# A conditioned two-layer block on 8 Trainium2 cores: the first norm's gain on VectorE, key weights during the weight stream, mixer products signalled by chunk

## Chip, cores and metric

One Trainium2 chip, all 8 NeuronCores. Each core runs the same program on its own 16 of the 128 sequences (1,024 tokens of 256 features); the cores exchange nothing. The metric is the device time of the slowest core, in microseconds. TensorE multiplies matrices into PSUM, VectorE and ScalarE do elementwise work and empty PSUM, GpSimd does a little elementwise work, and SyncE (SP) issues the DMAs. Each engine runs its own queue in order and waits on semaphores.

## What is computed

A low-rank mixer whose weights depend on a condition vector, then an attention and MLP layer with FiLM (a scale and a shift per sequence and feature):

```
h  = gelu(layernorm(cond) @ W1 + b1)              # 16 x 256 per core
a1, bb1, a2, bb2 = split(h @ W2 + b2, 4)          # W2: 256 x 8192, each part 256 x 8 per sequence
x1 = x + ((gelu((x @ a1) @ bb1)) @ a2) @ bb2      # the mixer
h1 = rmsnorm(x1, norm1_w) * (1 + scale1) + shift1 # scale1, shift1 = split(cond @ film1_w + film1_b)
Q, K, V = h1 @ q_w + q_b, h1 @ k_w + k_b, h1 @ v_w + v_b
x2 = x1 + softmax(Q K^T / 16) V @ proj_w + proj_b # per sequence of 64 tokens
h2 = rmsnorm(x2, norm2_w) * (1 + scale2) + shift2
out = x2 + gelu(h2 @ mlp_w1 + mlp_b1) @ mlp_w2 + mlp_b2
```

All data are float32. The attention and MLP products are made from two parts of each operand (a float32r cast, "high", and the remainder, "low"), three matmuls each.

## The kernel before

Features lie on partitions (`KT` = 2 halves of 128), tokens in `NCH` = 4 chunks of 256. Nothing is scheduled by a tool: the order on each engine is the order in which its block calls the functions, written out by hand.

**Stream.** One SP queue brings 14 MB. W2 comes in pieces: quarters m = 0, 1, 2 (a1, bb1, a2) of four pieces each (L375), then the last quarter (bb2) as three pieces and two half pieces (L384, L386); x stands behind quarter 0. Behind the last piece come the first FiLM weights (`film_raw`, L387), the query and key weights (`qk_sb`, L388), the value and projection weights (L389), and the MLP weights with the second FiLM weights (L391 to L393). TensorE turns each piece into a factor as it lands (`factor`, L989; `last_factor`, L1003). Between these stand the mixer's own products: `to_rank`, `from_rank` and, for the last product, `from_rank_half(0)` and `from_rank_half(1)` (L1064), each over the four chunks with one signal (`z_mm[1]`) behind the fourth. `keep_busy` (L1211) is a matmul of ones into an unused bank, there for TensorE's clock.

**End of the mixer.** TensorE's queue is `order_half(1)`, `film_products(0)` (L1077, which waits for the FiLM weights), `from_rank_half(1)`, `film_transpose(0)` (L1083), `score_weights` (L950: q_w k_w^T into `g_ps`, for keys and queries in one product), `mean_square(0, 0)` (L1092), `mean_square(0, 1)` (L1096), then bias products (L973), `value_weights`, `bias_transpose` (L980), the second FiLM products and `keys(0)` (L1106). VectorE's `mixed(c, h)` (L706) adds x to half h of chunk c and gives `x1`. ScalarE squares `x1` (`square`, L503), empties `g_ps` (`g_evacuate`, L467) and makes 1/rms (`inv_rms`, L509, L512) from the mean square.

**First norm.** `gain(f, c)` on GpSimd (L437) multiplies x1 by the scale (norm weight and FiLM), for f = 0 (first norm) as soon as the chunk's x1 and the FiLM values are there, for f = 1 (second norm) behind the attention's residual. VectorE then does `norm_film(n, c)`: times 1/rms (L720), plus the shift (L723); then `high_h1` (L736, the cast) and `low_h1` (L745, the remainder), on which the keys and values wait. `square_sum` (L714) adds the two halves of a square, and `g_low` (L727) makes the low part of the key weights.

**Attention and entry to the MLP.** VectorE's queue runs chunk by chunk: norm, cast, row maxima (L759 to L768), `normalize` (L775), `attended(c)` (L784: the residual, x2), the second norm, and `high_h2`, `low_h2` (L741, L749). TensorE's first MLP product, `up(0)` (L911), waits for `low_h2(1)`. From there to the end no line of the change takes part.

Of the kernel before, what the change touches and what calls it, by code (L numbers as in the profile page):

```python
# [29 lines left out]
KT = D // P  # L30
# [23 lines left out]
def build_program(nc):  # L54
# [21 lines left out]
    with ctx:  # L76
# [132 lines left out]
        g_ps, vp_ps = ps_q[2], ps_q[3]  # L209
# [3 lines left out]
        turned_ps = [ps[:, 0:D] for ps in (ps_c[NCH - 1], ps_c[0])]  # L213
        y_ps = ps_c[NCH - 2][:, 0:C]
# [77 lines left out]
        x1_done = sem("x1_done")  # L292
        sq_done = [sem(f"sq{n}_done") for n in range(2)]
# [77 lines left out]
        def _(sp):  # L371
            for m in range(3):
# [8 lines left out]
                if m == 0:  # L381
                    sp.dma_start(x_t[:, :, :, :], x_d).then_inc(x_in, 16)
            for n in range(3):
                sp.dma_start(last_rows(n // KT, n % KT), w2c_pairs_d[n]).then_inc(pairs_in[n], 16)  # L384
# [3 lines left out]
            sp.dma_start(qk_sb[:, :, :, :], qk_d).then_inc(qk_in, 16)  # L388
# [19 lines left out]
        def _(pool):  # L408
# [20 lines left out]
            def gain(f, c):  # L429

                if f == 0:
                    pool.wait_ge(x1_done, c + 1)
                else:
                    pool.wait_ge(x2_done, KT * (c + 1))
                pool.wait_ge(film_done[f], 1)
                to = (h1, h2)[f][c]
                pool.tensor_tensor(per_seq(to), per_seq(x1[c]), of_film(f, 0, c), ALU.mult).then_inc(gain_done[f], 1)  # L437
# [4 lines left out]
            for f in range(2):  # L442
                for c in range(NCH):
                    gain(f, c)
# [3 lines left out]
        def _(act):  # L448
# [44 lines left out]

            def square(n, c):
# [10 lines left out]
            def inv_rms(n, c):  # L505
# [3 lines left out]
                act.activation(rstd[n][c % 2][:, :], ps_c[c][:, 0:C], ACT.Ln, bias=eps_rms[:, :],  # L509
# [47 lines left out]
            factor_evacuate(0)  # L557
            factor_evacuate(1)
# [7 lines left out]
            factor_half(1)  # L566
            ordered_half(1)
            square(0, 0)
            square(0, 1)
            g_evacuate()  # L570
# [61 lines left out]
        def _(dve):  # L632
# [69 lines left out]
            def mixed(c, h):  # L702

                dve.wait_ge(z_mm[1], h + 1)
# [4 lines left out]
            def square_sum(n, c):  # L709
                dve.wait_ge(sq_done[n], c + 1)  # L710
                if c >= BY_HALVES[n] + 2:
                    dve.wait_ge(ms_mm[n], c - 1)
                s = sq[n][c % 2]
                dve.tensor_tensor(row[n][c % 2][:, :], s[:, 0, :], s[:, 1, :], ALU.add).then_inc(row_done[n], 1)  # L714

# [105 lines left out]
            own_rows(0)  # L821
            a_evacuate(1)
# [6 lines left out]
            make_film(0)  # L829
            mixed(2, 1)  # L830
            mixed(3, 1)
            square_sum(0, 1)
            g_low()
# [538 lines left out]
```

## Time and profile before

| What | us |
|---|---|
| Median of 3 runs (lowest, highest) | 121.66 (121.27, 121.91) |
| The profiled execution's own time | 122.77 |
| Its span: slowest core, fastest core | 121.0, 119.0 |
| Busy on the slowest core (core 6): TensorE, VectorE, ScalarE, GpSimd | 104.0, 65.9, 56.4, 12.9 |
| Chain that ended last: TensorE, DMA, VectorE | 66%, 14%, 9% |

The span is the time from a core's first to its last instruction; the profiled execution's time stands 1.77 us above the span of its slowest core. Busy shares are means over stages with different limits: DMA engines are full up to about 45 us, VectorE is busy nearly all of 45 to 72 us, TensorE from there to the end. The granted TensorE clock is 1.000 of full speed (2.4 GHz) on five cores over the whole span; on cores 3, 6 and 7 the mean is 0.972 to 0.986, since it falls to one half (1.2 GHz) for some microseconds of the stream.

### The profile page before, as it was taken

The numbers are of one execution on the slowest core, as the hardware profiler recorded it, in microseconds if no ns is written. First come the engines' busy times: TensorE is split into PE (matmuls) and PEld (weight loads), VectorE is DVE, ScalarE is ACT, GpSimd is POOL, SyncE is SP. The second block draws the span as 40 slices with busy tenths as digits, with TensorE's granted clock in tenths as the row PEclk, the third lists the DMA queues.
The fourth block names the chain that finished last, engine by engine and source line by source line (L and its number), as shares of the span: only waits on it lengthen the run. The fifth ranks groups of instructions, "written<-read, shape, count | busy, mean of one in ns | idle before, by whom it ended". The sixth has DMA issues, their size and how long they took to land.

```text
span 121.0 us, 2055 instructions; the slowest of 8 cores (119.0 to 121.0 us)
## 1 busy us (share of the span) xinstructions
PE 104.0 (86%) x774; PEld 78.4 (65%) x774; DVE 65.9 (55%) x149; ACT 56.4 (47%) x122; POOL 12.9 (11%) x28
## 2 busy tenths in 40 slices
PE   0049968499889997999999799999999999999890
PEld 0047523144566755999987788788888888888580
DVE  0162011000114789999899999785398468302861
ACT  4052010014622498878887549787993055002400
POOL 7000000000003292000044000240000000000000
PEclk9999999955899999999999999999999999999999
DMA  2999999999999992000000000000000130000004
GB/s 60 291 264 303 316 356 299 340 320 356 322 326 324 324 336 104 5 3 0 5 0 0 0 0 0 5 0 0 0 0 0 50 129 3 0 0 0 0 0 173
DMA packets 4377, 15.17 MB, mean 125 GB/s; under 512 B 504, under 2 KB 776, under 8 KB 3984
## 3 DMA queue, kind: packets, MB, share of 16 engines
q1 hardware_dynamic: 4368, 15.04, 38.8%
q8 instruction: 6, 0.10, 0.3%
q14 instruction: 3, 0.02, 0.1%
HBM read 13.99 MB, written 1.05 MB: 124 GB/s over the span
## 4 chain that ended last, share of the span: by engine, by line
PE 66%; DMA 14%; DVE 9%; SPq 4%; ACT 2%; issue 2%; DVEq 0%
DMA stream<-cond_w 14%; PE ps_q L911 7%; PE ps_q L912 7%; PE ps_q L913 7%; PE ps_c L911 6%; PE ps_c L912 6%; PE ps_c L913 6%; PE ps_c L1106 4%; DVE stream L723 4%; PE ps_q L989 3%; SPq L375 3%; PE ps_c L1153 2%; DVE stream L720 2%; PE ps_q L1003 2%; PE ps_c L1044 2%
## 5 line engine op out<-in xcount | busy, mean ns | idle before, releaser
L554 ACT ACTIVATE x_sb<-ps_q,head_sb 128x512 f32<-128x512 f32 x16 | 11.0, 689 | 16.5 <-PE ps_q L913 16.5
L794 DVE TENSOR_TENSOR gelu_lo<-x_sb,gelu_hi 128x512 fp32r<-128x512 f32 x16 | 11.8, 739 | 3.7 <-ACT x_sb L554 2.9
L911 PE MATMUL ps_c<-gelu_hi,w_hi 128*128 128x512 f32 (+1 forms) x34 | 12.9, 380 | 0.7 <-DVE gelu_lo L794 0.7
L437 POOL TENSOR_TENSOR stream<-stream,film_sb 128x512 f32<-128x512 f32 x8 | 9.6, 1214 | 32.7 <-DVE stream L784 30.4
L911 PE MATMUL ps_q<-h_hi,w_hi 128*128 128x512 f32 x32 | 13.0, 405 | 0.0
L912 PE MATMUL ps_c<-gelu_hi,w_lo 128*128 128x512 f32 (+1 forms) x34 | 12.8, 377 | 0.0
L913 PE MATMUL ps_c<-gelu_lo,w_hi 128*128 128x512 f32 (+1 forms) x34 | 12.8, 377 | 0.0
L912 PE MATMUL ps_q<-h_hi,w_lo 128*128 128x512 f32 x32 | 12.5, 390 | 0.0
L913 PE MATMUL ps_q<-h_lo,w_hi 128*128 128x512 f32 x32 | 12.5, 390 | 0.0
L989 PE MATMUL ps_q<-stream,hid 128*32 128x256 f32 x96 | 9.6, 531 | 2.0 <-DMA stream<-cond_w 2.0
L677 DVE COPY a_sb<-ps_c 128x256 f32<-128x256 f32 x2 | 0.8, 424 | 17.9 <-PE ps_c L1016 17.9
L791 DVE CAST gelu_hi<-x_sb 128x512 fp32r<-128x512 f32 x8 | 3.4, 428 | 9.1 <-ACT x_sb L554 7.6
L911 PEld LDWEIGHTS ps_c<-gelu_hi,w_hi 128*128 128x128 f32 x34 | 6.4, 188 | 2.3 <-DVE gelu_lo L794 1.1
L723 DVE TENSOR_TENSOR stream<-stream,film_sb 128x512 f32<-128x512 f32 x8 | 7.7, 964 | 0.3
L989 PEld LDWEIGHTS ps_q<-stream,hid 128*32 128x32 f32 x96 | 3.1, 138 | 6.8 <-issue 3.5
L720 DVE TENSOR_TENSOR stream<-stream,rstd 128x512 f32<-128x512 f32 x8 | 6.0, 752 | 2.2 <-ACT rstd L512 2.2
L913 PEld LDWEIGHTS ps_c<-gelu_lo,w_hi 128*128 128x128 f32 x34 | 6.4, 188 | 1.2
L912 PEld LDWEIGHTS ps_c<-gelu_hi,w_lo 128*128 128x128 f32 x34 | 6.4, 188 | 1.2
L911 PEld LDWEIGHTS ps_q<-h_hi,w_hi 128*128 128x128 f32 x32 | 6.0, 188 | 1.3
L913 PEld LDWEIGHTS ps_q<-h_lo,w_hi 128*128 128x128 f32 x32 | 6.0, 188 | 1.3
L912 PEld LDWEIGHTS ps_q<-h_hi,w_lo 128*128 128x128 f32 x32 | 6.0, 188 | 1.1
L919 PE MATMUL ps_q<-ident,cond_n 16*128 16x16 f32 x2 | 0.4, 258 | 6.9 <-DVE cond_n L639 6.9
(156 smaller groups left out, 208.2 us busy)
## 6 DMA issues: line engine op xcount, KB each, us to landing
stream<-cond_w SPq DMA_DIRECT2D x15, 512.0 KB, 16.6
stream<-mlp_w SPq DMA_DIRECT2D x2, 1024.0 KB, 19.8
x_sb<-x_t SPq DMA_DIRECT2D x1, 1024.0 KB, 12.6
film_raw<-film SPq DMA_DIRECT2D x2, 512.0 KB, 19.1
out_t<-gz SPq DMA_DIRECT2D x3, 256.0 KB, 2.2
stream<-cond_w SPq DMA_DIRECT2D x2, 256.0 KB, 18.6
qk_sb<-qk_t SPq DMA_DIRECT2D x1, 512.0 KB, 18.7
vp_in_sb<-v_t_proj SPq DMA_DIRECT2D x1, 512.0 KB, 20.2
```

The costliest lines, as they stand in the source:

```text
L375: sp.dma_start(w2c_sb(m)[:, k, odd].rearrange("p g d -> p (g d)"), w2c_d[m, k, odd]).then_inc(w2c_in[m][k][odd], 16)
L437: pool.tensor_tensor(per_seq(to), per_seq(x1[c]), of_film(f, 0, c), ALU.mult).then_inc(gain_done[f], 1)
L554: act.activation(gelu_f[:, n % UR, :], u_slot[n % UR][:, :], ACT.Gelu, bias=cols["mlp_b1"][:, j:j + 1]).then_inc(gelu_done, 1)
L720: dve.tensor_tensor(h, h, rstd[n][c % 2][:, :].unsqueeze(1).broadcast_to([P, KT, C]), ALU.mult).then_inc(scaled[n], 1)
L723: dve.tensor_tensor(per_seq(h), per_seq(h), of_film(n, 1, c), ALU.add).then_inc(h_done[n], 1)
L791: dve.tensor_copy(gelu_hi[:, n % UR, :], gelu_f[:, n % UR, :]).then_inc(gelu_hi_done, 1)
L794: dve.tensor_tensor(gelu_lo[:, n % UR, :], gelu_f[:, n % UR, :], f32(gelu_hi[:, n % UR, :]), ALU.subtract).then_inc(gelu_lo_done, 1)
L911: pe.matmul(outp, w_hi, r_hi, start=start, stop=False)
L912: pe.matmul(outp, w_lo, r_hi, start=False, stop=False)
L913: return pe.matmul(outp, w_hi, r_lo, start=False, stop=stop)
L989: last = pe.matmul(factor_ps[m][32 * g:32 * g + 32, :], hid[:, k, odd, :], w2c_sb(m)[:, k, odd, g, :], start=False, stop=ends)
L1106: pe.matmul(half(ps_c[c], e), g[:, k, e * P:(e + 1) * P], hi[:, k, :], start=(k == 0 and g is g_hi), stop=False)
```

## The change

1. **Key weights in the stream.** The DMA of `qk_sb` moves from behind the FiLM weights to right behind x, ahead of W2's quarters 1, 2 and 3. `score_weights` moves from behind `film_transpose(0)` to ahead of the products of quarter 1, into another bank (`ps_c[1]`). `g_evacuate` (ScalarE) and `g_low` (VectorE) move up with it. `from_rank` now waits for `g_low`, as it overwrites that bank.
2. **Gain on VectorE.** The four gains of the first norm go from GpSimd to VectorE, each shortly ahead of its `norm_film(0, c)` (the first one ahead of `square_sum(0, 1)`). Those of the second norm stay on GpSimd.
3. **Signals by chunk.** `from_rank_half(1)` signals after each chunk; `mixed(c, 1)` waits for its own chunk.
4. **Half squares ahead.** Of chunks 0 and 1 the first half of x1 is squared as soon as it is there, the second half after `mixed(c, 1)`; chunk 0's mean square is made in two parts, one on each side of `film_transpose(0)`, in a bank of its own (`ps_q[2]`).
5. Five more `keep_busy` matmuls stand in the stream.

On TensorE, from the mixer's input product (x_sb, a_sb) to the factor pieces of quarter 2; `stream,hid` is a factor piece's product, `ones_f` is `keep_busy`, `qk_sb` is `score_weights`. Before:

```order
L1029 MATMUL ps_c<-x_sb,a_sb 32x256 x8
L930 MATMUL ps_q<-b_sb,sel 128x256
L989 MATMUL ps_q<-stream,hid 32x256 x16
L1036 MATMUL ps_c<-b_rows,chunk_order 128x256
L989 MATMUL ps_q<-stream,hid 32x256 x4
L1044 MATMUL ps_c<-y_sb,b_sb 128x256 x8
L989 MATMUL ps_q<-stream,hid 32x256 x8
```

After:

```order
L1047 MATMUL ps_c<-x_sb,a_sb 32x256 x8
L949 MATMUL ps_q<-b_sb,sel 128x256
L969 MATMUL ps_c<-qk_sb 128x256 x4
L1007 MATMUL ps_q<-stream,hid 32x256 x16
L1240 MATMUL ps_q<-ones_f 128x128 x2
L1054 MATMUL ps_c<-b_rows,chunk_order 128x256
L1007 MATMUL ps_q<-stream,hid 32x256 x4
L1063 MATMUL ps_c<-y_sb,b_sb 128x256 x8
L1007 MATMUL ps_q<-stream,hid 32x256 x4
```

The key weights' four products stand ahead of quarter 1's sixteen, and `keep_busy` fills part of the place behind them.

On TensorE, from the FiLM products to the bias products, before:

```order
L1077 MATMUL ps_q<-film_raw,head_sb 32x128 x8
L1064 MATMUL ps_c<-y_sb,b_sb 128x256 x4
L1083 MATMUL ps_q<-ident,film_rows 128x128
L950 MATMUL ps_q<-qk_sb 128x256 x4
L1092 MATMUL ps_c<-sq_0,ones_f 128x256 x2
L1096 MATMUL ps_c<-row_1,ones_f 128x256
```

After:

```order
L1099 MATMUL ps_q<-film_raw,head_sb 32x128 x8
L1083 MATMUL ps_c<-y_sb,b_sb 128x256 x4
L1110 MATMUL ps_q<-sq_0,ones_f 128x256
L1105 MATMUL ps_q<-ident,film_rows 128x128
L1114 MATMUL ps_q<-sq_0,ones_f 128x256
L1127 MATMUL ps_c<-row_1,ones_f 128x256
```

The key weights are gone from between the FiLM transpose and the mean square; the FiLM products still stand ahead of the mixer's last product.

On VectorE, from making the FiLM values (film_add, film_mul) to the first cast (h_hi), before:

```order
L699 TENSOR_TENSOR film_sb<-film_sb,film_mul 128x64
L706 TENSOR_TENSOR stream<-ps_c,x_sb 128x256 x2
L714 TENSOR_TENSOR row_1<-sq_1 128x256
L727 SCALAR_TENSOR_TENSOR g_lo<-ps_q,g_hi 128x512
L720 TENSOR_TENSOR stream<-stream,rstd_0 128x512
L723 TENSOR_TENSOR stream<-stream,film_sb 128x512
L673 COPY bias_rows<-ps_q 96x256
L736 CAST h_hi<-stream 128x2x256
```

After:

```order
L707 TENSOR_TENSOR film_sb<-film_sb,film_mul 128x64
L729 TENSOR_TENSOR stream<-stream,film_sb 128x512
L724 TENSOR_TENSOR row_1<-sq_1 128x256
L714 TENSOR_TENSOR stream<-ps_c,x_sb 128x256 x2
L735 TENSOR_TENSOR stream<-stream,rstd_0 128x512
L738 TENSOR_TENSOR stream<-stream,film_sb 128x512
L681 COPY bias_rows<-ps_q 96x256
L751 CAST h_hi<-stream 128x2x256
```

`g_low` has left this place, and the gain (L729) has come in; the other three gains stand ahead of the next three norms in the same way.

The diff, its core:

```diff
-        g_ps, vp_ps = ps_q[2], ps_q[3]
+        g_ps, vp_ps = ps_c[1], ps_q[3]
...
         turned_ps = [ps[:, 0:D] for ps in (ps_c[NCH - 1], ps_c[0])]
+        def square_ps(n, c):
+            return ps_q[2][:, 0:C] if (n, c) == (0, 0) else ps_c[c][:, 0:C]
+
         y_ps = ps_c[NCH - 2][:, 0:C]
...
                     sp.dma_start(x_t[:, :, :, :], x_d).then_inc(x_in, 16)
+                    sp.dma_start(qk_sb[:, :, :, :], qk_d).then_inc(qk_in, 16)
             for n in range(3):
...
             sp.dma_start(film_raw[0][:, :, :], film_d[0]).then_inc(film_in[0], 16)
-            sp.dma_start(qk_sb[:, :, :, :], qk_d).then_inc(qk_in, 16)
             sp.dma_start(vp_in_sb[:, :, :, :], vp_d).then_inc(vp_in, 16)
...
-            def gain(f, c):
-
-                if f == 0:
-                    pool.wait_ge(x1_done, c + 1)
-                else:
-                    pool.wait_ge(x2_done, KT * (c + 1))
-                pool.wait_ge(film_done[f], 1)
-                to = (h1, h2)[f][c]
-                pool.tensor_tensor(per_seq(to), per_seq(x1[c]), of_film(f, 0, c), ALU.mult).then_inc(gain_done[f], 1)
+            def gain(c):
+                pool.wait_ge(x2_done, KT * (c + 1))
+                pool.wait_ge(film_done[1], 1)
+                pool.tensor_tensor(per_seq(h2[c]), per_seq(x1[c]), of_film(1, 0, c), ALU.mult).then_inc(gain_done[1], 1)
...
                 pool.memset(pt_sb[c][:, :, :], 0.0).then_inc(pt_cleared, 1)
-            for f in range(2):
-                for c in range(NCH):
-                    gain(f, c)
+            for c in range(NCH):
+                gain(c)
...
+
+            def first_half_square(c):
+                act.wait_ge(x1_half, c + 1)
+                act.activation(sq[0][c][:, 0, :], x1[c][:, 0, :], ACT.Square).then_inc(sq_half, 1)
+
+            def second_half_square(c):
+                act.wait_ge(x1_done, c + 1)
+                act.activation(sq[0][c][:, 1, :], x1[c][:, 1, :], ACT.Square).then_inc(sq_done[0], 1)
...
             factor_evacuate(0)
+            g_evacuate()
             factor_evacuate(1)
...
             factor_half(1)
+            first_half_square(0)
             ordered_half(1)
-            square(0, 0)
-            square(0, 1)
-            g_evacuate()
+            first_half_square(1)
+            second_half_square(0)
+            second_half_square(1)
             inv_rms(0, 0)
...
-                dve.wait_ge(z_mm[1], h + 1)
+                dve.wait_ge(z_mm[1], h * (c + 1) + 1)
                 dve.wait_ge(x_in, 16)
...
                 dve.tensor_tensor(row[n][c % 2][:, :], s[:, 0, :], s[:, 1, :], ALU.add).then_inc(row_done[n], 1)
+
+            def gain(c):
+                dve.wait_ge(x1_done, c + 1)
+                dve.wait_ge(film_done[0], 1)
+                dve.tensor_tensor(per_seq(h1[c]), per_seq(x1[c]), of_film(0, 0, c), ALU.mult).then_inc(gain_done[0], 1)
...
             own_rows(0)
+            g_low()
             a_evacuate(1)
...
             make_film(0)
+            gain(0)
+            square_sum(0, 1)
             mixed(2, 1)
             mixed(3, 1)
-            square_sum(0, 1)
-            g_low()
             norm_film(0, 0)
...
             film_evacuate(1)
+            gain(1)
             square_sum(0, 2)
...
             row_max(0)
+            gain(2)
             norm_film(0, 2)
...
             attended(0)
+            gain(3)
             norm_film(0, 3)
...
                 pe.wait_ge(qk_in, 16)
-                pe.wait_ge(factor_out, 3)
                 fused_product(g_ps, wq_t, wk_t, g_mm)
...
                 pe.wait_ge(y_done, 1)
+                pe.wait_ge(g_lo_done, 1)
                 for d in range(KT):
...
                                      start=True, stop=True)
-                last.then_inc(z_mm[1], 1)
+                    if h == 1:
+                        last.then_inc(z_mm[1], 1)
+                if h == 0:
+                    last.then_inc(z_mm[1], 1)
...
+
+            def mean_square_first():
+
+                pe.wait_ge(sq_half, 1)
+                pe.matmul(square_ps(0, 0), ones_f[:, :], sq[0][0][:, 0, :], start=True, stop=False)
+
+            def mean_square_second():
+                pe.wait_ge(sq_done[0], 1)
+                pe.matmul(square_ps(0, 0), ones_f[:, :], sq[0][0][:, 1, :], start=False, stop=True).then_inc(ms_mm[0], 1)
...
             factor_open(2)
+            score_weights()
             for k in range(KT):
...
                     factor(1, k, odd)
+            pe.wait_ge(const_done, 1)
+            keep_busy(2)
             order_b()
...
             factor(2, 0, 1)
+            keep_busy(1)
             factor(2, 1, 0)
...
             factor(2, 1, 1)
+            keep_busy(2)
             a_transpose(1)
-            pe.wait_ge(const_done, 1)
             keep_busy(2)
...
             from_rank_half(1)
+            mean_square_first()
             film_transpose(0)
-            score_weights()
-            mean_square(0, 0)
+            mean_square_second()
             mean_square(0, 1)
...
```

## Rows read from the trace of the kernel before

**Rows 1.** Timeline, TensorE, end of the mixer, core 6, then core 1 (start us, us, what, idle)

```profile
core 6 of [0, 1, 2, 3, 4, 5, 6, 7], span 121.0 us
39.49 0.71 PE L1064 MATMUL ps_c<-y_sb,b_sb 32*128 32x256 f32 x8
core 1 of [0, 1, 2, 3, 4, 5, 6, 7], span 120.5 us
38.52 0.65 PE L1077 MATMUL ps_q<-film_raw,head_sb 128*32 128x128 f32 x16 [0.99 <-DMA film_raw<-film]
39.10 0.71 PE L1064 MATMUL ps_c<-y_sb,b_sb 32*128 32x256 f32 x8
```

**Rows 2.** SP's issues of film and qk on core 1, each with its time to landing

```profile
19.60 1.05 SPq L387 DMA_DIRECT2D film_raw<-film  x1
DMA to landing us min/median/max: 18.9/18.9/18.9
20.70 1.87 SPq L388 DMA_DIRECT2D qk_sb<-qk_t  x1
DMA to landing us min/median/max: 19.1/19.1/19.1
```

**Rows 3.** The same for core 6

```profile
18.96 1.52 SPq L387 DMA_DIRECT2D film_raw<-film  x1
DMA to landing us min/median/max: 18.5/18.5/18.5
20.52 0.64 SPq L388 DMA_DIRECT2D qk_sb<-qk_t  x1
DMA to landing us min/median/max: 18.7/18.7/18.7
```

**Rows 4.** Windows, core 6: length, PE PEld DVE ACT POOL busy, PEclk, DMA, GB/s

```profile
24.00:28.00 4.00, 3.56 (x22) 1.93 (x26) 0.00 (x0) 0.77 (x2) 0.00 (x0) 0.51 1.04 329
```

**Rows 5.** Timeline, VectorE, core 6: the three operations beside GpSimd, then alone

```profile
42.00 0.90 DVE L714 TENSOR_TENSOR row<-sq 128x256 f32<-128x256 f32 x1
44.12 1.23 DVE L720 TENSOR_TENSOR stream<-stream,rstd 128x512 f32<-128x512 f32 x1 [0.57 <-ACT rstd L512]
45.38 1.42 DVE L723 TENSOR_TENSOR stream<-stream,film_sb 128x512 f32<-128x512 f32 x1
49.24 0.41 DVE L714 TENSOR_TENSOR row<-sq 128x256 f32<-128x256 f32 x1
49.57 0.68 DVE L720 TENSOR_TENSOR stream<-stream,rstd 128x512 f32<-128x512 f32 x1
50.28 0.69 DVE L723 TENSOR_TENSOR stream<-stream,film_sb 128x512 f32<-128x512 f32 x1
```

**Rows 6.** Timeline, GpSimd, core 6: its four gains at the first norm

```profile
41.57 4.67 POOL L437 TENSOR_TENSOR stream<-stream,film_sb 128x512 f32<-128x512 f32 x4 [2.33 <-DVE film_sb L699]
```

**Rows 7.** Timeline, core 6, from the mixer's end to the first cast: VectorE, then TensorE

```profile
47.05 0.41 DVE L736 CAST h_hi<-stream 128x512 fp32r<-128x512 f32 x1
40.30 1.89 PE L950 MATMUL ps_q<-qk_sb 128*128 128x256 f32 x8
43.58 0.41 PE L973 MATMUL ps_q<-qk_sb,bias_cols 128*32 128x256 f32 x2
47.19 0.39 PE L980 MATMUL ps_q<-ident,bias_rows 96*128 96x96 f32 x2 [0.62 <-DVE bias_rows L673]
48.07 0.39 PE L1106 MATMUL ps_c<-h_hi,g_hi 128*128 128x256 f32 x1
```

**Rows 8.** Timeline, core 6, later: VectorE's second cast to the last, TensorE's first MLP product

```profile
51.01 0.43 DVE L736 CAST h_hi<-stream 128x512 fp32r<-128x512 f32 x1
59.34 0.88 DVE L784 SCALAR_TENSOR_TENSOR stream<-ps_c,att_bias,stream 128x256 f32<-128x256 f32 x2 [0.46 <-PE ps_c L1153]
70.17 0.69 DVE L749 TENSOR_TENSOR h_lo<-stream,h_hi 128x512 fp32r<-128x512 f32 x1
70.91 0.50 PE L911 MATMUL ps_q<-h_hi,w_hi 128*128 128x512 f32 x1
```

More of the change, by code:

```diff
@@ L292, in build_program @@
         x1_done = sem("x1_done")
+        sq_half = sem("sq_half_done")
         sq_done = [sem(f"sq{n}_done") for n in range(2)]
@@ L508, in inv_rms @@
                     act.wait_ge(scaled[n], c - 1)
-                act.activation(rstd[n][c % 2][:, :], ps_c[c][:, 0:C], ACT.Ln, bias=eps_rms[:, :],
+                act.activation(rstd[n][c % 2][:, :], square_ps(n, c), ACT.Ln, bias=eps_rms[:, :],
                                scale=1.0 / D).then_inc(ln_row[n], 1)
@@ L710, in square_sum @@
                 dve.wait_ge(sq_done[n], c + 1)
+                if (n, c) == (0, 1):
+                    dve.wait_ge(sq_half, 2)
                 if c >= BY_HALVES[n] + 2:
@@ L1120, in values @@
                     pe.wait_ge(film_done[0], 1)
-                if c == 1:
-                    pe.wait_ge(g_lo_done, 1)
                 hi, lo = in_pair(h_hi, c), in_pair(h_lo, c)
```

## Prediction

> **What bounds the kernel now.** I read the cores first, then TensorE's timeline up to the mixer's end, the DMA issues with their landings, and VectorE's and TensorE's timelines from there to the MLP. Call X the moment at which `from_rank_half(1)`, the mixer's last product, starts. On core 6, the slowest, X is 39.49 and the span 121.0; on core 1 X is 39.10 and the span 120.5 [rows 1]. So 81.5 and 81.4 us follow on X, and whoever starts X last sets the time. The question falls in two: what the change does to X, and what it does to the 81.5.
>
> X hangs on the DMA queue. On core 1 TensorE stood 0.99 us waiting for the FiLM weights, began their products at 38.52 and X at 39.10 [rows 1]; the weights landed at 19.60 + 18.9 = 38.50 [rows 2], so X comes 0.60 after that landing. On core 6 they landed at 18.96 + 18.5 = 37.46 [rows 3], which would give X = 38.06; X was 1.43 later because the granted clock was 0.51 (1.2 GHz) between 24 and 28 us and TensorE fell behind the queue [rows 4]. The DMA share of that stretch is 1.04: the queue has no gap into which a transfer could be moved.
>
> Behind X, VectorE is the tight engine. The first cast comes at 47.05, X + 7.56 [rows 7]. From `attended(0)` at 59.34, for which it waited 0.46 on TensorE, to `low_h2(1)`, which ends at 70.17 + 0.69 = 70.86, it has work throughout, and `up(0)` starts at 70.91, X + 31.42 [rows 8].
>
> **The key weights' DMA.** It moves ahead of the last 6.3 MB of W2 and of the FiLM weights, which now wait for its 512 KB. The bytes ahead of and including the FiLM weights are then those that before ended with the key weights, so the FiLM weights land when the key weights did: on core 1 at 20.70 + 19.1 = 39.80 [rows 2], on core 6 at 20.52 + 18.7 = 39.22 [rows 3]. That is 1.30 and 1.76 later. The last W2 pieces move by as much and still land ahead of the FiLM weights, so they add nothing. What lies behind (value, MLP weights) keeps its place. With the same 0.60, X becomes 40.40 on core 1 and 39.82 on core 6. The latest X goes from 39.49 to 40.40: **+0.91**. On core 6 alone it would be +0.33, since there the later landing takes up TensorE's lag.
>
> **The key weights' product.** 1.89 us of TensorE leave the place right behind X [rows 7] and enter the stream ahead of quarter 1. There they cost nothing as long as TensorE still waits on the queue at quarter 1's last pieces, which land 1.3 to 1.8 us later than now; if the cover is gone, the cost is at most the 1.89, and it is TensorE's lag of the first rival. The new wait of `from_rank` on `g_low` has the four pieces of quarter 1 (over 5 us of the queue) as cover.
>
> **Behind X, from the first cast back.** GpSimd's four gains run from 41.57 to 46.24 [rows 6]. Beside them VectorE's sum takes 0.90 where it takes 0.41 alone, the product with 1/rms 1.23 for 0.68, the shift 1.42 for 0.69 [rows 5]: 0.49 + 0.55 + 0.73 = 1.77 are given back. `g_low` leaves (0.69, as the row of the shift for the same size, PSUM as a source not being shown to differ), and a wait of 0.57 on ScalarE goes [rows 5], because the mean square no longer stands behind the key weights. The signal by chunk brings `mixed(0, 1)` forward by about three quarters of the product's 0.71 [rows 1], some 0.5. In comes the first gain, 0.69 by the shift's row (the same operands and size) [rows 5]. Sum: 1.77 + 0.69 + 0.57 + 0.5 − 0.69 = 2.8 at most. But TensorE now makes the FiLM transpose behind a half mean square (about 0.4 by the add of the same 256 columns, as nearest row), and VectorE stands for it: **about 2.1 to 2.4** earlier at the first cast, X + 5.3.
>
> **TensorE takes half of it back.** `keys(0)` stands behind bias products, value weights, a transpose and the second FiLM products: 43.58 to 48.07, 4.49 us, of which 0.62 is a wait for VectorE that goes [rows 7], so 3.87. These start behind chunk 1's mean square, which needs VectorE's `square_sum(0, 1)`; that now stands behind film values and the first gain, and ends about X + 2.9 (a copy 0.3, two adds of 0.4, the transpose's wait and two small film operations 0.9, all estimates at or below twice the 0.41 row of 256 columns; the gain 0.69, the sum 0.41). With 0.7 for the mean square (the mixer's product of [rows 1] as nearest row) `keys(0)` comes at X + 7.5 instead of 48.07 − 39.49 = 8.58: **1.1 earlier**. VectorE's own next work (bias vectors, the values' low part, the copy of the second FiLM rows) waits for the same TensorE run, so its lead shrinks to 1.1 as well.
>
> **The other three gains eat the rest.** The second stands ahead of `norm_film(0, 1)`: VectorE issues such an operation in 0.6 to 0.7 (49.57 to 50.28 is one step [rows 5]). I count 0.65. The second cast, at 51.01 or X + 11.52 before [rows 8], then comes only about 0.9 earlier (the wait for the second FiLM copy, which gave way to the gain, covers part of it); the third gain leaves about 0.2 to 0.3 by chunk 0's `normalize`. TensorE keeps up to 0.65 of its lead to the first attention product, because VectorE's 0.46 of waiting ahead of `attended(0)` [rows 8] is slack that is used up. So `attended(0)` comes about 0.65 earlier, and the fourth gain, right behind it, takes 0.65. From there VectorE's run of 11.52 us is unchanged: `up(0)` at X + 31.4, **a change of 0.0**. Bounds: if the third and fourth gain fell wholly into waits, the lead of 0.9 would stay, −0.9; if the lead at `attended(0)` were lost and the fourth gain paid twice, once for itself and once more for the gain of the second norm that GpSimd starts there (0.73 by the shift's row), +0.7. I take 0.0, since each step above has its row.
>
> On that last meeting the Trainium skill, page SBUF — State Buffer, section "Who interferes with whom", says that a VectorE instruction with two SBUF inputs and a GpSimd instruction that reads SBUF lock each other out for the whole of the earlier one. By it a full GpSimd gain, 1.17 (4.67 for four), would be paid where the row shows 0.73, and the sum would be 0.4 higher; the row decides.
>
> **The sum.** Profiled execution 122.77 + 0.91 + 0.0 = 123.7. The profiled execution is 1.11 above the median of the timed runs; I carry the difference over: 121.66 + 0.91 = **122.6**.
>
> **Rivals.** *The low clock comes back.* TensorE still idles between the pieces of the stream, and core 6's lag of 1.43 [rows 1, 3, 4] would stand on the later landing: X = 39.82 + 1.43 = 41.25, 1.76 above 39.49, so 123.4. For it: the later pieces leave the same gaps. Against: the key weights' product and five more `keep_busy` fill part of them. The Trainium skill, page TensorE: Matmul & The Clock Gate, section "HAM oscillation — how this bites in real kernels", tells that a matmul loop whose work per piece is shorter than its wait for the next goes back to the lower clock; by that rule this rival holds.
>
> *The lead outlives the landing (not slower).* If VectorE's third and fourth gain fall into waits, 0.9 stays. Against the shift of 0.33 that a core like 6 pays, this gives 121.66 + 0.33 − 0.9 = 121.1; it decides where the lead at `up(0)` is above the shift of the latest X. For it: the shift is small wherever a lagging core set the time. Against: core 1 shows no lag, and VectorE shows no waits behind 59.34.
>
> *Even.* The latest X moves by 0.33 to 0.9 and 0.3 to 0.5 of the lead stays: 121.9.
>
> *The change does not do what it says:* GpSimd's gains might not have been what slowed VectorE. Then 1.77 are not given back and the lead at the first cast is 0.4 instead of 2.1; the fourth gain and the third then cost: 122.6 + 0.7 = 123.3. The rows alone and beside speak against it; I count it with the first rival.
>
> **Chances.** Forecast, 122.3 to 123.0: 0.42. Low clock (and the case just named): 0.22. Even: 0.24. Lead kept: 0.12. About 0.5% (0.6 us) is what a measurement of this kernel can tell from no change. Faster 0.12, within 0.24, slower 0.64. The range takes in the clock's 123.4 and reaches down into the even case and a little below it: 121.3 to 123.6.
>
> **What would show it.** On core 1 the FiLM weights land near 39.8 and their products wait for DMA; X near 40.4 on the latest core; span minus X near 81.5. The first sum, product and shift take 0.41, 0.68 and 0.69; first cast near X + 5.3, `keys(0)` near X + 7.5, `attended(0)` near X + 19.2, `up(0)` near X + 31.4 with VectorE unbroken ahead of it. The forecast is wrong if `up(0)` comes at X + 30.9 or sooner, if the FiLM weights land where they did, or if TensorE's clock keeps X well behind the landing.

## The result and the profile after

The changed kernel takes 123.67 us (123.50 to 125.09), beside 121.91 (121.27 to 122.66) for the kernel before in the same comparison; the ratio is 1.0178, interval 1.0119 to 1.0237. By the ratio that is some 2.2 us, between the medians 1.76. Run again later (r2 below), the changed kernel stood at 1.0141 of the kernel before, interval 1.0109 to 1.0173.

The cores of the profiled execution, whose own time is 123.67 (core, span, granted clock):

```profile
core 0: 121.2 us, clock 1.000
core 1: 120.6 us, clock 1.000
core 2: 119.6 us, clock 1.000
core 3: 121.7 us, clock 0.997
core 4: 121.9 us, clock 0.996
core 5: 121.8 us, clock 1.000
core 6: 121.7 us, clock 0.997
core 7: 120.2 us, clock 0.986
```

Two things are read here. The time is 123.67 − 121.9 = 1.77 above the slowest span, as it was before (122.77 − 121.0 = 1.77). And four cores stand together at the end, 3 to 6, where before two lagging ones stood out.

What these four wait for is seen on TensorE's timeline, core 4 (slowest) and then core 1 (start, duration, what, idle time before it). L1047 is the mixer's input product, L969 the key weights' product, now in the stream, L1099 the FiLM products, L1083 the mixer's last product, that is X. They answer to [rows 1]:

```profile
core 4 of [0, 1, 2, 3, 4, 5, 6, 7], span 121.9 us
18.18 1.94 PE L1047 MATMUL ps_c<-x_sb,a_sb 128*32 128x256 f32 x16 [0.52 <-DVE a_sb L685]
...
21.19 3.78 PE L969 MATMUL ps_c<-qk_sb 128*128 128x256 f32 x8
...
39.67 0.65 PE L1099 MATMUL ps_q<-film_raw,head_sb 128*32 128x128 f32 x16
40.24 0.71 PE L1083 MATMUL ps_c<-y_sb,b_sb 32*128 32x256 f32 x8
core 1 of [0, 1, 2, 3, 4, 5, 6, 7], span 120.6 us
17.55 1.07 PE L1047 MATMUL ps_c<-x_sb,a_sb 128*32 128x256 f32 x16 [0.52 <-DVE a_sb L685]
...
19.17 1.99 PE L969 MATMUL ps_c<-qk_sb 128*128 128x256 f32 x8
...
38.34 0.64 PE L1099 MATMUL ps_q<-film_raw,head_sb 128*32 128x128 f32 x16 [1.01 <-DMA film_raw<-film]
38.91 0.71 PE L1083 MATMUL ps_c<-y_sb,b_sb 32*128 32x256 f32 x8
```

And the issue of the FiLM weights on core 4 with its time to landing, as in [rows 2, 3]:

```profile
19.86 1.35 SPq L392 DMA_DIRECT2D film_raw<-film  x1
...
DMA to landing us min/median/max: 17.1/17.1/17.1
```

On core 1 TensorE still waits for the FiLM weights and X follows the landing. On core 4 they landed at 19.86 + 17.1 = 36.96 and nobody waited: TensorE began with them 2.71 later, because it was late itself. It carried the key weights' product in 3.78 us where core 1 took 1.99. The lag is older than that product: the input product ahead of it took 1.94 where core 1 took 1.07, and the key weights' product began 2.02 later. Of the 3.81 by which core 4 is behind at that product's end, 1.79 are the product's own. The same holds for all five cores with a slow input product, 0 and 3 to 6: their X is 1.91 to 3.28 behind the landing. Cores 0, 1 and 5 of the kernel before had a slow input product too (1.93 to 1.94), but no key weights' product behind it, and there X is only 0.60 to 0.98 behind the landing. The windows' row of core 4 for that stretch (length, PE, PEld, DVE, ACT, POOL busy, PEclk, DMA share, GB/s) shows TensorE busy throughout, and a granted clock of 1.00 at which eight such matmuls take 1.99 on core 1:

```profile
19.00:25.00 6.00, 6.00 (x26) 3.31 (x22) 0.42 (x1) 0.00 (x0) 0.00 (x0) 1.00 1.00 341
```

Behind X, core 4, VectorE's timeline (it answers to [rows 5, 7, 8]; L724 is the sum, L735 the product with 1/rms, L738 the shift, L751 the cast, L799 `attended(0)`):

```profile
43.00 0.42 DVE L724 TENSOR_TENSOR row<-sq 128x256 f32<-128x256 f32 x1
...
43.99 0.68 DVE L735 TENSOR_TENSOR stream<-stream,rstd 128x512 f32<-128x512 f32 x1
44.71 0.69 DVE L738 TENSOR_TENSOR stream<-stream,film_sb 128x512 f32<-128x512 f32 x1
...
45.66 0.41 DVE L751 CAST h_hi<-stream 128x512 fp32r<-128x512 f32 x1
...
50.94 0.43 DVE L751 CAST h_hi<-stream 128x512 fp32r<-128x512 f32 x1
...
59.49 0.88 DVE L799 SCALAR_TENSOR_TENSOR stream<-ps_c,att_bias,stream 128x256 f32<-128x256 f32 x2
...
61.00 1.42 DVE L735 TENSOR_TENSOR stream<-stream,rstd 128x512 f32<-128x512 f32 x1
```

and on TensorE `keys(0)` and `up(0)`, on GpSimd the second norm's first gain:

```profile
47.76 0.39 PE L1137 MATMUL ps_c<-h_hi,g_hi 128*128 128x256 f32 x1
...
71.78 0.50 PE L930 MATMUL ps_q<-h_hi,w_hi 128*128 128x512 f32 x1
```

```profile
60.45 1.42 POOL L436 TENSOR_TENSOR stream<-stream,film_sb 128x512 f32<-128x512 f32 x1 [20.45 <-DVE stream L799]
```

With X = 40.24 the first cast is X + 5.42, `keys(0)` X + 7.52, the second cast X + 10.70, `attended(0)` X + 19.25 without a wait ahead of it, `up(0)` X + 31.54, and the span X + 81.66. Everything that the change gained at the first norm is gone by `up(0)`; what is left is a later X.

### The profile page after: what moved, and what is told of

Its sections match the earlier page's. It is cut to its first block, busy times and chain, and to the rows that moved or that the text cites. A ratio compares the mean times of both kernels' runs of the same rounds, so it can differ in the third digit from the quotient of the medians.

```text
span 121.9 us, 2077 instructions; the slowest of 8 cores (119.6 to 121.9 us)
## 1 busy us (share of the span) xinstructions
PE 106.2 (87%) x784; PEld 80.3 (66%) x784; DVE 67.0 (55%) x153; ACT 56.5 (46%) x124; POOL 8.2 (7%) x24
## 4 chain that ended last, share of the span: by engine, by line
PE 72%; DVE 15%; DMA 5%; issue 4%; ACT 2%; SPq 1%; DVEq 0%
PE ps_q L1007 7%; PE ps_q L930 6%; PE ps_q L931 6%; PE ps_q L932 6%; PE ps_c L930 6%; PE ps_c L931 6%; PE ps_c L932 6%; DMA head_sb<-cond_head 5%; PE ps_c L969 3%; DVE stream L738 3%; DVE stream L735 3%; PE ps_q L949 3%; PE ps_c L1047 2%; PE ps_q L1240 2%; PE ps_c L1182 2%
## 5 line engine op out<-in xcount | busy, mean ns | idle before, releaser
L1007 PE MATMUL ps_q<-stream,hid 128*32 128x256 f32 x96 | 8.4, 481 | 0.0
L436 POOL TENSOR_TENSOR stream<-stream,film_sb 128x512 f32<-128x512 f32 x4 | 4.9, 1231 | 37.6 <-DVE stream L799 37.6
L735 DVE TENSOR_TENSOR stream<-stream,rstd 128x512 f32<-128x512 f32 x8 | 6.2, 778 | 1.7 <-ACT rstd L518 1.6
L738 DVE TENSOR_TENSOR stream<-stream,film_sb 128x512 f32<-128x512 f32 x8 | 6.3, 782 | 0.3
L556 ACT ACTIVATE gelu_hi<-ps_q,head_sb 128x512 fp32r<-128x512 f32 x8 | 5.5, 691 | 1.4 <-PE ps_c L932 1.2
## 6 DMA issues: line engine op xcount, KB each, us to landing
stream<-mlp_w SPq DMA_DIRECT2D x2, 1024.0 KB, 19.2
stream<-cond_w SPq DMA_DIRECT2D x2, 256.0 KB, 17.1
```

The costliest lines, as they stand in the source:

```text
L436: pool.tensor_tensor(per_seq(h2[c]), per_seq(x1[c]), of_film(1, 0, c), ALU.mult).then_inc(gain_done[1], 1)
L556: act.activation(gelu_hi[:, n % UR, :], u_slot[n % UR][:, :], ACT.Gelu, bias=cols["mlp_b1"][:, j:j + 1]).then_inc(gelu_hi_done, 1)
L735: dve.tensor_tensor(h, h, rstd[n][c % 2][:, :].unsqueeze(1).broadcast_to([P, KT, C]), ALU.mult).then_inc(scaled[n], 1)
L738: dve.tensor_tensor(per_seq(h), per_seq(h), of_film(n, 1, c), ALU.add).then_inc(h_done[n], 1)
L1007: last = pe.matmul(factor_ps[m][32 * g:32 * g + 32, :], hid[:, k, odd, :], w2c_sb(m)[:, k, odd, g, :], start=False, stop=ends)
```

## The experiments

Three theories were put up for the later X and the unchanged rest. **T1**: TensorE's own lag, made by the key weights' product and the added fillers (`keep_busy`) in the stream. **T2**: the queue, since 512 KB more stand ahead of the FiLM weights. **T3**: the gains on VectorE cost behind X what they save. Runs e1 to e4 shared one chip and its runs of the kernel before; r1, r2, e5 and e6 a second; e7 to e10 a third. Each ratio is to the kernel before on the same chip. The table gives, from the profiled execution of each, the mean over the eight cores of the FiLM weights' landing (start of the issue plus time to landing) and of X, the largest X − landing of a core, and the median over the cores of `up(0)` − X and of span − X.

| run | ratio to before, interval | landing | X | largest X − landing | up(0) − X | span − X |
|---|---|---|---|---|---|---|
| before, first profile | | 37.39 | 38.42 | 2.10 | 31.46 | 81.53 |
| after, first profile | 1.0178 [1.0119, 1.0237] | 37.71 | 39.52 | 3.28 | 31.57 | 81.55 |
| r1, before again | 0.9992 [0.9961, 1.0024] | 37.45 | 38.31 | 1.54 | 31.44 | 81.48 |
| r2, after again | 1.0141 [1.0109, 1.0173] | 39.22 | 40.16 | 2.36 | 31.59 | 81.55 |
| e1, key weights back | 1.0070 [1.0019, 1.0121] | 37.47 | 38.51 | 1.59 | 31.88 | 82.10 |
| e2, key weights only | 1.0032 [0.9987, 1.0076] | 38.71 | 39.50 | 1.45 | 30.66 | 80.62 |
| e3, the DMA only | 1.0165 [1.0091, 1.0239] | 38.91 | 40.74 | 3.79 | 31.41 | 81.41 |
| e4, no added fillers | 1.0165 [1.0057, 1.0273] | 39.35 | 40.01 | 0.86 | 31.61 | 81.60 |
| e5, signals by chunk only | 1.0031 [0.9994, 1.0068] | 37.46 | 38.40 | 1.82 | 31.39 | 81.52 |
| e6, signals and two gains | 0.9985 [0.9953, 1.0016] | 37.59 | 38.41 | 1.20 | 31.19 | 81.28 |
| e7, last gain back | 1.0075 [1.0040, 1.0110] | 38.69 | 39.68 | 2.05 | 30.90 | 80.92 |
| e8, after, swapped | 1.0192 [1.0134, 1.0249] | 38.71 | 39.49 | 1.74 | 32.21 | 82.22 |
| e9, e6 swapped | 1.0063 [1.0020, 1.0107] | 37.62 | 38.70 | 2.38 | 31.97 | 81.92 |
| e10, product later | 1.0266 [1.0210, 1.0321] | 38.64 | 41.15 | 4.11 | 31.59 | 81.52 |

**Both kernels again.** r1 is the kernel before and r2 the changed kernel, unaltered.

> The kernel before, once more, to see all its executions by core. If the gap between a run's time and its slowest core's span is fixed (1.78 us in every run so far), the timed runs differ only by the slowest core's span, and the slowest core is one whose mixer ended late. Theory 1 and 2: most cores start the mixer's last product 0.6 us after the FiLM weights' landing, near 37.5 to 38.5, and the few that lag behind it set the time: slowest span 119.5 to 121.5, time 121.3 to 123.3.

> The changed kernel, once more, on the chip of the other runs. Theories 1 and 2: slowest span 121.7 to 122.5, time 123.5 to 124.3, 1 to 2% above before; 81.5 us follow on the start of the mixer's last product, as before, on every core whose clock holds.

The landing moved by 39.22 − 37.45 = 1.77 and the mean X by 1.85: here the queue is nearly the whole shift. Core 6 of r2, the issue with its landing and TensorE behind it:

```profile
20.44 1.00 SPq L392 DMA_DIRECT2D film_raw<-film  x1
...
DMA to landing us min/median/max: 19.7/19.7/19.7
```

```profile
40.20 0.65 PE L1099 MATMUL ps_q<-film_raw,head_sb 128*32 128x128 f32 x16 [0.91 <-DMA film_raw<-film]
40.77 0.71 PE L1083 MATMUL ps_c<-y_sb,b_sb 32*128 32x256 f32 x8
```

TensorE stood 0.91 for weights that landed at 40.14, and X is that + 0.63. On core 1 of r2 it is the other cause: they landed at 38.54, but X was 40.90. Its windows' row shows the lower clock in a stretch ahead in which TensorE has gaps (2.87 busy of 4.00):

```profile
30.00:34.00 4.00, 2.87 (x18) 1.92 (x17) 0.03 (x1) 1.64 (x3) 0.00 (x0) 0.64 0.98 354
```

**The DMA alone (e3).** The kernel before, with nothing but the key weights' issue moved.

```diff
                     sp.dma_start(x_t[:, :, :, :], x_d).then_inc(x_in, 16)
+                    sp.dma_start(qk_sb[:, :, :, :], qk_d).then_inc(qk_in, 16)
...
             sp.dma_start(film_raw[0][:, :, :], film_d[0]).then_inc(film_in[0], 16)
-            sp.dma_start(qk_sb[:, :, :, :], qk_d).then_inc(qk_in, 16)
```

> The kernel before with only the DMA of the key weights moved ahead of quarter 1; the product stays where it was. Theory 2 (the queue): the FiLM weights land 1.3 to 1.7 us later and the time is 123.2 to 123.5 us. Theory 1 (TensorE's lag): the landing moves by the 0.3 us seen between the two profiled executions, and the time is 121.9 to 122.3 us.

One moved issue costs as much as the whole change, 1.0165. The landing is at 38.91, 1.44 above that of e1, which ran on the same chip with the issue in its old place. And TensorE falls to the lower clock on some cores. On core 1 it had idled longer between the pieces: it is busy 7.14 of the 10.00 us from 23 to 33, where core 1 of the first profile of before has 8.99. Core 1's windows and its end of the mixer:

```profile
30.00:34.00 4.00, 2.76 (x17) 1.70 (x18) 0.37 (x1) 1.69 (x3) 0.00 (x0) 0.66 1.05 352
34.00:38.00 4.00, 4.00 (x51) 2.33 (x49) 0.48 (x2) 0.15 (x1) 0.00 (x0) 0.50 0.98 331
```

```profile
41.73 0.64 PE L1077 MATMUL ps_q<-film_raw,head_sb 128*32 128x128 f32 x16
42.31 0.71 PE L1064 MATMUL ps_c<-y_sb,b_sb 32*128 32x256 f32 x8
```

No wait stands ahead of L1077: these weights had landed at 38.52, and on this core X stands 3.79 behind that landing: TensorE's lag makes it late. That the later queue brings this lag on is argued, not shown: cores of the kernel before fall to the lower clock too ([rows 4]).

**Key weights' part alone (e2)**: the DMA, the product in the stream, its two evacuations and the fillers; gains, signals and squares as before.

```diff
+            score_weights()
             for k in range(KT):
                 for odd in range(2):
                     factor(1, k, odd)
+            pe.wait_ge(const_done, 1)
+            keep_busy(2)
...
-            score_weights()
             mean_square(0, 0)
```

> The kernel before with the key weights moved into the stream (DMA, product, parts, added keep_busy) and nothing else. Theories 1 and 2: the mixer's last product starts as late as in the changed kernel (near 40.2 on the latest core), and behind it some 0.7 us are won since the gains stay on GpSimd: about 123.0 us. Theory 3: no loss, 121.9 us or less.

X is a microsecond later than in e1 (39.50 to 38.51), but with the product gone from behind X `up(0)` comes at X + 30.66, 0.78 earlier than in r1. The two nearly cancel: 1.0032, below the 1.01 or so that T1 and T2 had for it (123.0 us) and near T3's no loss. The later X is thus only part of what the whole change costs.

**The rest without that part (e1)**: the changed kernel with DMA, product and evacuations back, fillers out. The first square then shares a bank with the value weights, which wait for it.

```diff
+            sp.dma_start(qk_sb[:, :, :, :], qk_d).then_inc(qk_in, 16)
             sp.dma_start(vp_in_sb[:, :, :, :], vp_d).then_inc(vp_in, 16)
...
             film_transpose(0)
+            score_weights()
             mean_square_second()
```

> The changed kernel with the key weights as before (DMA behind the FiLM weights, product behind the FiLM transpose, high and low part there, no added keep_busy); gains on VectorE, signals by chunk and half squares stay. Theory 1 (TensorE's lag): the product in the stream, on the cores whose matmuls run at the low rate there, puts TensorE behind the queue. Then the mixer's last product starts as early as in the kernel before, 1.8 us earlier than in the changed one, and behind it the gains cost some 0.7 us, because the product is back on that path: about 122.5 us. Theory 2 (the queue): the same, since the DMA goes back too. Theory 3 (the gains are the cost): 123.7 us, as the changed kernel.

The landing is back at 37.47 and X at 38.51, as in the kernel before, and 1.0070 is the 122.5 us of T1 and T2. Yet that is 0.7% above the kernel before: `up(0)` is at X + 31.88. Gains, signals and half squares bring nothing by themselves; with the product in their way they cost 0.4. The two parts do not add up: −0.78 and +0.44 would be −0.34, and the whole change has +0.1.

**Without the added fillers (e4)**: the changed kernel less its five new `keep_busy` matmuls, which stand in three groups.

```diff
-            keep_busy(2)
             order_b()
...
-            keep_busy(1)
             factor(2, 1, 0)
...
-            keep_busy(2)
             a_transpose(1)
```

> The changed kernel without the five added keep_busy matmuls. Theory 1 (TensorE's lag): on the cores that run behind the queue their 1.5 us are on the path, so the last product starts 0.8 to 1.5 us earlier: 122.2 to 122.9 us. Theory 2 (the queue): 123.7 us. If the matmuls hold the clock up, a fall of the clock in the stream makes it 124 us or more.

TensorE's lag is gone: X is 0.65 behind the landing on the mean, 0.86 at most. The time is not better, 1.0165. The landing is late without any help from TensorE (39.35), and core 2, 124.1 long, has its lower clock behind X instead, so that its `up(0)` is at X + 33.82:

```profile
42.00:46.00 4.00, 3.08 (x12) 1.38 (x13) 3.21 (x8) 2.65 (x7) 0.00 (x0) 0.50 0.96 298
```

The fillers are thus not the cause of the loss, against T1 as first put. How much of the lag went with them is not told apart here, since the later landing hides some of it.

**The product where TensorE waits (e10)**: `score_weights()` behind quarter 1's four pieces, in place of a group of two fillers; ScalarE's two evacuations change places to match.

```diff
-            score_weights()
             for k in range(KT):
                 for odd in range(2):
                     factor(1, k, odd)
             pe.wait_ge(const_done, 1)
-            keep_busy(2)
+            score_weights()
```

> The changed kernel with the key weights' product behind quarter 1's four pieces (in place of two filler matmul groups) and not ahead of them; the DMA stays early. If the product in the stream is what makes TensorE lag (it runs at half rate, 3.7 us, on the cores that were latest), a place in which TensorE waits for the queue gives back what it cost: X at the FiLM landing + 0.6 on all cores, latest X 0.5 to 1 earlier, ratio about 1.008. If the queue sets the time, the landing stays late and the ratio stays near 1.014.

Both expectations missed; it is the slowest of all. It splits in two. On cores 0, 1, 5 and 7 the product took 3.78 and their X is 41.78 to 42.38; on cores 2, 3, 4 and 6 it took 1.99 to 2.18 and X is 39.81 to 40.48. The landings of all eight lie between 38.27 and 39.24. Core 7, then core 2:

```profile
core 7 of [0, 1, 2, 3, 4, 5, 6, 7], span 123.3 us
17.28 1.07 PE L1047 MATMUL ps_c<-x_sb,a_sb 128*32 128x256 f32 x16 [0.52 <-DVE a_sb L685]
...
21.21 0.64 PE L1007 MATMUL ps_q<-stream,hid 128*32 128x256 f32 x8 [1.08 <-DMA stream<-cond_w]
...
23.90 1.08 PE L1007 MATMUL ps_q<-stream,hid 128*32 128x256 f32 x8 [0.66 <-DMA stream<-cond_w]
24.91 3.78 PE L969 MATMUL ps_c<-qk_sb 128*128 128x256 f32 x8
...
41.80 0.71 PE L1083 MATMUL ps_c<-y_sb,b_sb 32*128 32x256 f32 x8
core 2 of [0, 1, 2, 3, 4, 5, 6, 7], span 121.3 us
17.85 1.93 PE L1047 MATMUL ps_c<-x_sb,a_sb 128*32 128x256 f32 x16 [0.52 <-DVE a_sb L685]
...
24.85 1.99 PE L969 MATMUL ps_c<-qk_sb 128*128 128x256 f32 x8
...
39.81 0.71 PE L1083 MATMUL ps_c<-y_sb,b_sb 32*128 32x256 f32 x8
```

Their windows from 25 to 29, in the same order, have the granted clock at 0.50 and at 1.00:

```profile
25.00:29.00 4.00, 4.00 (x10) 3.11 (x10) 0.00 (x0) 0.66 (x2) 0.00 (x0) 0.50 1.00 333
```

```profile
25.00:29.00 4.00, 3.50 (x30) 2.51 (x34) 0.69 (x1) 1.25 (x3) 0.00 (x0) 1.00 0.97 334
```

So the product is not free in the stream: at the lower clock it takes 1.79 longer and X comes 1.99 later. Neither core waited for its landing (39.24 and 38.44), so no wait for the queue absorbed it. This is T1's mechanism with its size, though the place that should have hidden it did not.

What parts the two groups stands ahead in their rows. The four cores that took 3.78 had the input product at the quick rate, 1.07, and then waited for the pieces: core 7 is busy 3.02 of the 6.00 us from 19 to 25, and its matmuls turn slow at 23.90. The other four had the input product at the slow rate, 1.93 or 1.94, and were kept at work by it: core 2 is busy 5.60 of the same 6.00. The cores that were slow early are the ones that were quick later. Those four do not keep to the landing either: core 2 waits 0.50 for `g_low` ahead of `from_rank`, and their X is 1.37 to 1.94 behind it.

**X freed from the landing (e8)**: the changed kernel with the mixer's last product ahead of the FiLM products, and VectorE's additions to match.

```diff
-            film_products(0)
             from_rank_half(1)
+            film_products(0)
...
-            film_evacuate(0)
             mixed(0, 1)
             mixed(1, 1)
+            film_evacuate(0)
```

> The changed kernel, with from_rank_half(1) issued ahead of film_products(0) on TensorE, and VectorE's mixed(0, 1) and mixed(1, 1) ahead of film_evacuate(0). If the FiLM weights' landing is what delays X (the queue), X is freed from it: on the cores that waited for the landing X comes 1.2 to 1.5 earlier, the FiLM products start where they did, VectorE has two or three additions behind it before the FiLM rows come, and some 0.5 of the time comes back (ratio to the kernel before about 1.010). If TensorE's own lag delays X, X comes only 0.6 earlier (one FiLM product's time), the FiLM products 0.6 later, and the time stays (1.014 or more).

Core 4, L1083 now ahead of L1099:

```profile
39.89 0.71 PE L1083 MATMUL ps_c<-y_sb,b_sb 32*128 32x256 f32 x8 [0.37 <-ACT b_sb L486]
40.54 0.65 PE L1099 MATMUL ps_q<-film_raw,head_sb 128*32 128x128 f32 x16
```

Here the FiLM weights had landed at 38.15 and were not waited for on any core. The mean X is 0.2 earlier than in e7, which has the same landing (38.69), and `up(0)` is at X + 32.21, 0.62 further behind X than in r2, since the FiLM rows now follow X. TensorE's chain through the last pieces ends no sooner than the landing does; freeing X from one leaves it on the other. Ratio 1.0192.

**Behind X: e5, e6, e9, e7.** e5 is the kernel before with the signals by chunk; e6 adds gains 0 and 1 on VectorE, 2 and 3 staying on GpSimd; e9 adds to e6 the swap of e8.

```diff
-                dve.wait_ge(z_mm[1], h + 1)
+                dve.wait_ge(z_mm[1], h * (c + 1) + 1)
...
             make_film(0)
+            gain(0)
...
             film_evacuate(1)
+            gain(1)
```

> The kernel before with the signals by chunk alone (part 3). The start of the mixer's last product stays; behind it VectorE begins 0.5 us earlier, and by the walk through the queues 0.3 us of that reach the first MLP product: 81.2 us follow instead of 81.5, and the time falls by 0.3 us (0.25%). If VectorE's queue behind it takes all of it back: no change.

> The kernel before with the signals by chunk and the first two gains of the first norm on VectorE; the last two stay on GpSimd, and the key weights stay where they were. By the walk 80.9 us follow on the mixer's last product instead of 81.5: GpSimd no longer slows the first norm as much, and only two gains are added to VectorE, before it becomes the tight engine. Time 0.6 us (0.5%) below before. If a gain on VectorE costs its own time wherever it stands: 0.7 us slower.

> The kernel before, with the signals by chunk, gains 0 and 1 on VectorE, 2 and 3 on GpSimd, and the same swap of from_rank_half(1) and film_products(0). Without the swap this kernel stood at 0.9985 of the kernel before. The queue theory: X 0.6 to 1.2 earlier, FiLM products at their landing as before, ratio 0.993 to 0.996. TensorE's theory: FiLM rows 0.6 later eat it, 0.998 to 1.002.

The signals alone move `up(0)` by 0.05: as before, VectorE waits 0.57 for 1/rms ahead of the first product with it ([rows 5]; the same 0.57 on core 1 of e5), and the mean square for it stands on TensorE behind the key weights' product, not behind that signal. With the two gains it is 0.25 where 0.6 was expected, and the time, 0.9985, cannot be told from no change. The swap makes it worse here too, 1.0063, above what either theory had for it. e7 is the changed kernel with the fourth gain on GpSimd again:

```diff
+            pool.tensor_tensor(per_seq(h1[3]), per_seq(x1[3]), of_film(0, 0, 3), ALU.mult).then_inc(last_gain, 1)
...
-            gain(3)
```

> The changed kernel, but with the fourth gain of the first norm back on GpSimd. X is the start of the mixer's last product. My walk: behind X the fourth gain is 0.69 of VectorE's unbroken run before up(0), and GpSimd would make it at about X + 5, where VectorE works beside it (some 0.5 to 0.7 lost there, but there TensorE is waited for anyway). Expected up(0) at X + 30.9 to 31.0 in place of 31.5, span minus X near 81.0, and 0.4% less than the changed kernel (ratio to the kernel before 1.010). Rival: the gain beside GpSimd costs what it saves: 81.5 and 1.014 as for the changed kernel.

As worked out: `up(0)` from X + 31.59 to X + 30.90, one gain of 0.69, and the ratio from 1.0141 to 1.0075. Core 0, GpSimd, then VectorE beside it:

```profile
44.38 1.41 POOL L444 TENSOR_TENSOR stream<-stream,film_sb 128x512 f32<-128x512 f32 x1 [4.17 <-DVE stream L718]
```

```profile
44.22 0.68 DVE L742 TENSOR_TENSOR stream<-stream,rstd 128x512 f32<-128x512 f32 x1
44.93 1.42 DVE L745 TENSOR_TENSOR stream<-stream,film_sb 128x512 f32<-128x512 f32 x1
```

The one meeting costs VectorE 0.73 at a place where TensorE is waited for anyway; the first cast comes 0.73 later than in r2 (X + 6.15 to 5.42), the second cast at X + 10.71 as there. None of the versions beats the kernel before.

**T3 has its part.** Where the key weights' product is gone from behind X, as in e2, `up(0)` is at X + 30.66; with gains, signals and half squares on top it is at X + 31.59. The second cast is 0.34 earlier by them (X + 10.70 for 11.04), `up(0)` 0.93 later, of which the fourth gain is 0.69 by e7. So the whole change is a later X, less the 0.78 of the product, plus these 0.93.

## Why the prediction was wrong

**The sum's last step failed: "I carry the difference over".** The profiled execution of before was 1.11 above the median, and the step took 1.11 off the time after as well. But in every execution here, of every kernel, the time is 1.73 to 1.86 above its slowest span, so the 1.11 tells only how late the slowest core of that one execution was. The runs of the changed kernel do not lie 1.11 below its profile: 123.67 is their median. A run of before at the median of 121.66 had a slowest span of about 119.9 and, by the 81.5, its latest X near 38.4 (an estimate); after, the span is 121.9 and X 40.24. From median to median the span grew by 2.0 where the sum has 0.91 (by 1.76 from the median of the five runs, 121.91; the ratio says 2.2). The working had the larger numbers: a core that keeps to the landing goes up by 1.30 or 1.76, and 0.91 is what is left of that against the lag of core 6 in this one execution ("the later landing takes up TensorE's lag"). Of the 1.11 this lag is at most 0.5, the distance of core 6 from core 1 (121.0 to 120.5); the rest is core 1's own late landing.

**From profile to profile the +0.91 was met by luck.** The two profiled times differ by 123.67 − 122.77 = 0.90. But core 1, on whose landing the 0.91 rests, had its weights at 38.29 where 39.80 was forecast, and X at 38.91 for 40.40. The latest X, 40.24, is core 4's, by TensorE's lag and not by the queue. Two of the signs that the prediction names for being wrong are in this profile: a landing where it was, and an X well behind it.

**The queue step held, over several runs.** With the issue in its old place the mean landing was 37.39 to 37.62 in six profiles; with the issue early it was 38.64 to 39.35 in seven of eight. The forecast 1.30 and 1.76 lie in that. The eighth is the first profile of the changed kernel: +0.32 there, and core 1's 39.8 was not seen. Why the queue was quicker in that execution was not tested.

**"There they cost nothing" failed as well.** On core 4 the product took 3.78 for the 1.89 of [rows 7], and X stood 3.28 behind the landing: the first profile has a late X with an early landing. The cover was gone: from 25 to 35 TensorE is busy 10.00 of 10.00 us there, and 9.20 on core 1. e10 has the size: by the rate of the product its cores fall into two groups 2 us apart. The working had the bound, 1.89, and put it under the first rival. That rival's number, 123.4, is nearest to what was measured, and its cause is seen in the first profile, e3, e10 and core 1 of r2. By the Trainium skill, page TensorE: Matmul & The Clock Gate, section "HAM oscillation — how this bites in real kernels", work per piece that is shorter than the wait brings the lower clock back; core 7 of e10 agrees with it (0.64 of work behind a wait of 1.08, then 0.50). Core 1 of e3 fell to 0.50 with the work the longer part, 1.28 between waits of 0.70 and 0.73, so there the rows show the fall without that condition. In which of the two ways X becomes late varies from execution to execution; in the two profiles of the changed kernel the latest X is 40.24 by the lag and 40.90 by the lag, with 40.77 by the landing right behind it.

**Behind X the walk held.** First cast X + 5.42 (5.3 worked out), `keys(0)` 7.52 (7.5), `attended(0)` 19.25 (19.2), `up(0)` 31.54 (31.4), VectorE without a gap ahead of `attended(0)`. The three operations take 0.42, 0.68 and 0.69, so the rival by which the change does not do what it says is out. One term in it is not borne out: the signal by chunk, "some 0.5", gave 0.06 at the first cast when made alone (e5, X + 7.51 to 7.57). In the changed kernel `mixed(0, 1)` itself starts at 40.97, X + 0.73, where it started at 40.27, X + 0.78, on core 6 before: the term is 0.05. That the first cast came out all the same is partly luck: the half mean square, taken at about 0.4, moves the film values by only 0.11 (41.80, X + 1.56, for 40.94, X + 1.45). The second cast, meant to be 0.9 earlier, was 0.8. Neither the lead of 0.9 at `up(0)` nor the 0.3 to 0.5 of the even case is there.

**The second norm's meeting** costs 1.42 for 0.68 [rows 5], 0.74 where 0.73 was taken. It is no price of the change: the kernel before has it too, on the shift, beside a gain that runs from 60.30 to 61.72 on core 6:

```profile
60.85 1.42 DVE L723 TENSOR_TENSOR stream<-stream,film_sb 128x512 f32<-128x512 f32 x1
```

After the change, on core 4, GpSimd's gain ran from 60.45 to 61.87, VectorE's operation was issued at 61.00. By the rule of the Trainium skill's page SBUF — State Buffer, section "Who interferes with whom", it would begin when the gain ends and so finish at 61.87 + 0.68 = 62.55; it finished at 62.42. The trace is within 0.13 of it; by it the full gain is not paid because it had begun 0.55 earlier.

## What to carry to other kernels

Before a difference between a profiled run and the median is carried over, split it: what lies outside the slowest span, and what one late core had in that execution; only the first is sure to be there after the change. In a stream without a gap, a transfer that is moved forward delays what stands behind it (here by 1.0 to 2.0 us in seven of eight profiles), and the work moved with it is free only if its engine still waits afterwards, counted at the lower clock (here 3.78 us for 1.99). When an engine takes back work to end a contention, the last piece of that work to be moved should be one that falls into a wait, as the price of e7 shows.

## What was not expected of the hardware

The granted clock in the rows does not always tell at which rate a matmul ran: on core 4 it reads 1.00 from 19 to 25 us, while the eight products of L969 took 3.78 there and 1.99 on core 1. In e10 the same 3.78 stands beside a clock of 0.50, with the same 0.63 us for each of these matmuls (0.38 on core 1), so the duration is taken here as the better witness. And in e10 one program had the lower clock at one place on four cores and not on the other four; the four that kept the clock there are those that had been slow at the input product and so had no gaps behind it. That order is seen on all eight cores of one execution and was not tried further.
